# Non-local block and attention on eight cores: the own half of x is kept in SBUF and takes the outputs in place

### What is the reference?

```python
# layer 0: linear non-local block with batch norm
theta_x, phi_x, g_x = 1x1 convolutions of x, 256 -> 128 channels
f  = theta_x @ phi_x / n                    # no softmax
y  = f @ g_x
wy = conv1x1(y, w_w) + w_b                  # 128 -> 256
wy = batchnorm(wy)                          # mean and variance over batch and positions
x  = wy + x
# layer 1: self-attention
theta = conv1x1(x)                          # 32 channels, 4096 queries
phi, g = maxpool2(conv1x1(x))               # 32 and 128 channels, 1024 keys
attention = softmax(theta @ phi, axis=-1)
out = conv1x1(attention applied to g)       # 128 -> 256
return gamma * out + x
```

### Which lines change?

`x_own` (four tiles of own x, 16 KB per partition) is a buffer of its own. The first four `xl` loads go there instead of into the place of the low part; the split reads it and writes the low part to `xs`. `x_own` then serves as the addend of the outputs and as their place, so that `ostage`, `xadd`, the four `xadd` loads and the waits for them and for earlier stores are gone. The four `x_plain` loads of 512 KB become eight of 256 KB. `sww_s` and the key buffers take other places in SBUF.

```diff
+        x_own = sb("x_own", [P, NT, KT, CH])
...
-        ostage = sb("ostage", [P, KT, CH])
...
-        xadd = sb("xadd", [P, 2, KT, CH])
...
         def xl(p):
-            return xl_t[:, p, 1]
+            return x_own[:, p] if p < NT else xl_t[:, p, 1]
...
             for j in range(NC - NT):
-                sp.dma_start(x_plain[:, j], x_v[:, :, (NT + j) * CH:(NT + j + 1) * CH]).then_inc(plain_in[j], 16)
+                for k in range(KT):
+                    sp.dma_start(x_plain[:, j, k], x_v[:, k, (NT + j) * CH:(NT + j + 1) * CH]).then_inc(plain_in[j], 16)
...
-            def load_xadd(t):
-
-                sp.dma_start(xadd[:, t % 2], x_v[:, :, t * CH:(t + 1) * CH]).then_inc(xadd_in[t % 2], 16)
-
-            load_xadd(0)
-            load_xadd(1)
             for t in range(NT - 1):
                 for m in range(KT):
                     sp.wait_ge(y_ev, KT * t + m + 1)
-                    sp.dma_start(out_v[:, m, t * CH:(t + 1) * CH], ostage[:, m]).then_inc(stored[m], 16)
-                if t + 2 < NT:
-
-                    load_xadd(t + 2)
+                    sp.dma_start(out_v[:, m, t * CH:(t + 1) * CH], x_own[:, t, m]).then_inc(stored[m], 16)
...
-                            pe.wait_ge(plain_in[j], 16)
+                            pe.wait_ge(plain_in[j], 16 * KT)
...
             def y_out(t, m):

                 dve.wait_ge(y_mm, KT * t + m + 1)
-                dve.wait_ge(xadd_in[t % 2], 16 * (t // 2 + 1))
-                if t >= 1:
-
-                    dve.wait_ge(stored[m], 16 * t)
-                stt(ostage[:, m], o_bank(t), smc(S_FB + m), xadd[:, t % 2, m], ALU.add, ALU.add).then_inc(y_ev, 1)
+                stt(x_own[:, t, m], o_bank(t), smc(S_FB + m), x_own[:, t, m], ALU.add, ALU.add).then_inc(y_ev, 1)
...
             def y_out_last(h):
                 cols = column_half(h)
                 for m in range(KT):
                     dve.wait_ge(y_mm, KT * (NT - 1) + KT * h + m + 1)
-                    if h == 0:
-                        dve.wait_ge(xadd_in[(NT - 1) % 2], 16 * ((NT - 1) // 2 + 1))
-                        dve.wait_ge(stored[m], 16 * (NT - 1))
-                    stt(ostage[:, m, cols], y_half(h, m), smc(S_FB + m), xadd[:, (NT - 1) % 2, m, cols], ALU.add, ALU.add).then_inc(y_ev, 1)
+                    stt(x_own[:, NT - 1, m, cols], y_half(h, m), smc(S_FB + m), x_own[:, NT - 1, m, cols], ALU.add, ALU.add).then_inc(y_ev, 1)
```

More of the change, by code:

```diff
@@ L133, in nonlocal_then_attention @@
         vt_hi, vt_lo = sb("vt_hi", [P, KT, DV], F32R), sb("vt_lo", [P, KT, DV], F32R)
-        sww_s = sb("sww", [P, KT, DV])
         w1_parts = sb("w1_parts", [P, KT, 4 * D], F32R)
@@ L151, in nonlocal_then_attention @@
         oh, ol = sb("oh", [P, CH], F32R), sb("ol", [P, CH], F32R)
-        ostage = sb("ostage", [P, KT, CH])
+        keyp, key_b, key_h, key_l = sb("keyp", [P, PCH]), sb("key_b", [P, PCH]), sb("key_h", [P, PCH], F32R), sb("key_l", [P, PCH])
+        sww_s = sb("sww", [P, KT, DV])
         y_t = sb("y", [P, NT, 2, CH], F32R)
-        xadd = sb("xadd", [P, 2, KT, CH])
         x_plain = sb("x_plain", [P, NC - NT, KT, CH])
-        keyp, key_b, key_h, key_l = sb("keyp", [P, PCH]), sb("key_b", [P, PCH]), sb("key_h", [P, PCH], F32R), sb("key_l", [P, PCH])
         key_bias = sb("key_bias", [P, 1])
@@ L199, in nonlocal_then_attention @@
         vx_mm, vx_hi, vx_lo = sem("vx_mm"), sem("vx_hi"), sem("vx_lo")
-        xadd_in = [sem(f"xadd_in{i}") for i in range(2)]
         w_mm, w_sum, w_hi, w_lo = sem("w_mm"), sem("w_sum"), sem("w_hi"), sem("w_lo")
@@ L365, in _ @@
                     sp.wait_ge(y_ev, KT * (NT - 1) + KT * h + m + 1)
-                    sp.dma_start(out_v[:, m, (NT - 1) * CH:][:, column_half(h)], ostage[:, m, column_half(h)]).then_inc(stored[m], 16)
+                    sp.dma_start(out_v[:, m, (NT - 1) * CH:][:, column_half(h)], x_own[:, NT - 1, m, column_half(h)]).then_inc(stored[m], 16)
             for m in range(KT):
```

### What does the profiler show before the change?

The page is one execution under the profiler, slowest core; times in us unless marked ns, Lnnn a source line. Parts: engine busy times, 40 slices in busy tenths (PEclk is TensorE's granted clock), DMA queues, the critical chain, the costliest instruction groups (busy, mean ns, idle before and its releaser), DMA issues.

```text
span 184.1 us, 2962 instructions; the slowest of 8 cores (182.0 to 184.1 us)
## 1 busy us (share of the span) xinstructions
PE 170.8 (93%) x1104; PEld 147.4 (80%) x1104; DVE 132.2 (72%) x224; ACT 105.8 (57%) x187; POOL 33.3 (18%) x64
## 2 busy tenths in 40 slices
PE   6599979999999989999999998996989999899991
PEld 2599979999999979999886756784668787688990
DVE  1277359557885699779645598998897999757462
ACT  5265453455916693295336286688998976545210
POOL 2000003000000000000001148000365633653400
PEclk9969999999999999999999999999999999999999
DMA  6899999999999998100391011700000001513313
GB/s 150 249 335 269 324 336 330 327 328 280 298 317 339 300 333 288 43 4 0 68 342 50 0 29 36 235 4 2 2 0 2 0 0 61 168 60 111 117 62 114
DMA packets 12799, 29.04 MB, mean 158 GB/s; under 512 B 1392, under 2 KB 3184, under 8 KB 12784
## 3 DMA queue, kind: packets, MB, share of 16 engines
q1 hardware_dynamic: 12784, 28.85, 49.8%
HBM read 26.42 MB, written 2.10 MB: 155 GB/s over the span
## 4 chain that ended last, share of the span: by engine, by line
PE 56%; DVE 18%; DMA 14%; issue 3%; POOL 2%; ACT 2%; SPq 2%; DVEq 0%; POOLq 0%; ACTq 0%
DMA bgB<-in_bgB 8%; DVE nmax L1258 7%; PE psum L674 7%; PE psum L654 6%; PE psum L656 6%; PE psum L655 6%; PE psum L675 5%; PE psum L676 5%; DMA in_ring<-in_xT 5%; DVE pT L1275 3%; PE psum L919 3%; PE psum L677 3%; PE psum L706 2%; PE psum L711 2%; DVE xT L1119 2%
## 5 line engine op out<-in xcount | busy, mean ns | idle before, releaser
L674 PE MATMUL psum<-xT 128*128 128x258 f32 x128 | 44.5, 348 | 4.1 <-DVE xT L1116 2.3
L1119 DVE TENSOR_TENSOR xT<-in_ring,xT 128x1024 fp32r<-128x1024 f32 x29 | 35.1, 1221 | 14.9 <-ACT xT L491 14.9
L675 PE MATMUL psum<-xT 128*128 128x258 f32 x128 | 37.0, 289 | 0.0
L676 PE MATMUL psum<-xT 128*128 128x258 f32 x128 | 36.7, 287 | 0.0
L491 ACT CAST xT<-in_ring 128x1024 fp32r<-128x1024 f32 x29 | 30.2, 1053 | 10.7 <-DMA in_ring<-in_xT 10.7
L674 PEld LDWEIGHTS psum<-xT 128*128 128x128 f32 x128 | 25.0, 196 | 6.2 <-DVE xT L1116 2.2
L677 PE MATMUL psum<-xT 128*128 128x130 f32 x128 | 29.2, 228 | 0.0
L434 POOL TENSOR_SCALAR pT<-expT 128x1024 fp32r<-128x1024 f32 x16 | 22.3, 1396 | 37.2 <-ACT expT L593 37.2
L675 PEld LDWEIGHTS psum<-xT 128*128 128x128 f32 x128 | 25.2, 197 | 0.1
L1275 DVE TENSOR_TENSOR pT<-expT,pT 128x1024 fp32r<-128x1024 f32 x16 | 20.9, 1304 | 5.8 <-POOL pT L434 5.8
L676 PEld LDWEIGHTS psum<-xT 128*128 128x128 f32 x128 | 24.9, 195 | 0.0
(11 more groups left out here) (197 smaller groups left out, 314.8 us busy)
## 6 DMA issues: line engine op xcount, KB each, us to landing
in_ring<-in_xT SPq DMA_DIRECT2D x29, 512.0 KB, 12.7
xl<-in_x SPq DMA_DIRECT2D x8, 512.0 KB, 12.9
x_plain<-in_x SPq DMA_DIRECT2D x4, 512.0 KB, 7.5
xadd<-in_x SPq DMA_DIRECT2D x4, 512.0 KB, 4.1
in_ring<-in_xT SPq DMA_DIRECT2D x6, 256.0 KB, 6.7
out_y<-ostage SPq DMA_DIRECT2D x6, 256.0 KB, 2.6
out_y<-ostage SPq DMA_DIRECT2D x4, 128.0 KB, 1.9
wgtT<-in_wgtT SPq DMA_DIRECT2D x1, 256.0 KB, 12.6
```

The costliest lines, as they stand in the source:

```text
L674: nc.tensor.matmul(gram_bank(b, GRAM_C)[:, 0:SYMW], own[:, 0:P], own[:, 0:SYMW], start=first, stop=last)
L675: nc.tensor.matmul(gram_bank(b, GRAM_A)[:, 0:SYMW], low[:, 0:P], own[:, 0:SYMW], start=first, stop=False)
L676: nc.tensor.matmul(gram_bank(b, GRAM_B)[:, 0:SYMW], low[:, P:2 * P], own[:, 0:SYMW], start=first, stop=last)
L1119: tt(xT_lo(n), xt_in[:, n % XRING], xT_hi(n), ALU.subtract).then_inc(tr_lo, 1)
```

### What were the times without the change?

| | |
|---|---|
| time, median of 3 | 185.59 us |
| profiled execution: span of the slowest core (core 3) | 184.1 us |
| spans of the eight cores | 182.0 to 184.1 us |
| PE busy | 170.8 us (93%) |
| VectorE busy | 132.2 us (72%) |
| ScalarE busy | 105.8 us (57%) |
| GpSimd busy | 33.3 us (18%) |
| HBM read, written | 26.42 MB, 2.10 MB |
| chain that ended last, shares | PE 56%, DVE 18%, DMA 14% |

### What happened to the run time?

Run time went down by 0.7%.

| | before | changed |
|---|---|---|
| time, median of 20 runs | 185.34 us | 184.22 us |
| ratio to the kernel before, 95% interval | | 0.993, 0.991 to 0.995 |
| the same on a second chip, 23 and 12 runs | 184.91 us | 184.01 us, ratio 0.9957, 0.993 to 0.998 |
| profiled execution, slowest core | 184.1 us | 183.3 us |
| spans of the eight cores there | 182.0 to 184.1 us | 181.5 to 183.3 us |

A forecast was written before the change was run, and what follows sets the result against it. At the end the chain runs through a store that delays the last tile's second addition; in mid-attention other engines set the pace. Sum: 185.6 - 0.6 = 185.0 us, range 184.2 to 186.2.

The forecast's parts named there:

- The wait in the tail: Last output tile, slowest core: without the store wait before the second addition, the last addition starts 0.75 us earlier.
- the size on the other cores: End of the kernel, cores with shorter spans: store returned about when TensorE was ready, gain nearer 0.5 us.
- The total: Whole kernel: 0.6 us less, from 185.6 to 185.0 us; within 1% given 0.85.
- No value for the loads that went: Middle of attention: nothing waits for the four 512 KB loads of x, so their removal gains nothing.
- The eight smaller loads: After the last Gram product: eight issues take about 2.8 us longer, hidden by some 6 us of slack.
- the strongest danger: Plain loads land at 110 us instead of 98, far keys slip 3 us, time 188 us; slower by over 1%: 0.07.
- the last store follows as before: End of the kernel: the last store comes after the last addition as in the kernel before; no size given.

The follow-up runs named there:

- the repeat: The changed kernel run again with nothing edited, beside the kernel before on a second chip: 184.01 us against 184.91 us, ratio 0.9957.

### Why was the prediction right in its mechanism and short in its size?

**The main cause.** The kernel is faster because the last tile's additions no longer wait for the store of the tile ahead. Before, VectorE could add the second piece of the last tile only after a 256 KB store had left the shared staging tile, which took 2.56 us on the slowest core. From ScalarE's first copy of the last tile to the last addition (the tail, below) took 3.86 to 4.11 us on the eight cores before and 3.19 to 3.21 us after, 0.75 us less on the mean. Giving the last tile a staging tile of its own in the kernel before, all loads kept, brought the same 3.20 us and 184.72 us against 185.32 us (ratio 0.9949). Putting the wait back into the changed kernel brought a tail of 3.79 to 3.95 us and 185.03 us (ratio 0.9972).

**The wait in the tail: right, and exact on the core it was read from.** The sum for the slowest core put the last addition 0.75 us earlier. Measured from the same event, that core went from 3.97 to 3.21 us, 0.76 us.

**The step that failed: the size on the other cores.** The prediction gave the cores with the shorter spans about 0.5 us, because there the store "came back about when TensorE was ready", and took 0.6 us for the kernel. They gained 0.67 to 0.90 us. The premise misread the row. On core 0 the profile names TensorE's last product as what ended a gap of 0.57 us, but the second addition needs only the second product. With nothing to hold it, the second addition starts 1.94 to 1.95 us after ScalarE's first copy of the last tile on every core. In the kernel before it started after 2.59 to 2.85 us, just behind the landing of the store at 2.47 to 2.72 us. So the store held all eight cores, by about 0.65 us or more, and what holds the second addition pushes the two behind it as well.

**The total: short by about half.** Forecast was 0.6 us less; measured 1.1 us less between the medians, ratio 0.993, and 0.9 us less in the repeat, ratio 0.9957. The forecast time of 185.0 us was 0.8 us too high; 0.26 us of that is the kernel before, which took 185.34 us over 20 runs and not 185.6 us. In the mean span of the cores, the changed kernel on the second chip gained 0.64 us, the kernel with only the last staging tile 0.74 us and the one that loads own x a third time 0.77 us, each against the kernel before on the same chip. That is the tail's 0.75 us within 0.1 us, so no second cause common to all cores shows. The remaining 0.2 to 0.4 us sits in how much longer than the mean the slowest core is: 0.8 and 0.6 us in the two measurements of the changed kernel, 1.1 and 0.8 us in two sets of runs of the kernel before, but 0.9 to 1.0 us in three other kernels with the same short tail. Nothing ties it to the change, and its cause stays open.

**No value for the loads that went: right as far as the runs tell.** With own x loaded a third time again the kernel took 184.51 us (ratio 0.9935), and the 89.6 us from the first plain load to the last tile were the same in all kernels. One result stays unexplained: with the wait put back, the changed kernel's mean span was still 0.4 us below that of the kernel before (182.29 against 182.69 us).

**The eight smaller loads: right that they hide, wrong about what they do.** The prediction saw in them 2.8 us more of issue time with slack behind it, and as the strongest danger a landing at 110 us instead of 98. The issues took 1.0 us more (3.77 against 2.77 us on core 1), all had landed there by 98.0 us, and the far keys start 18.7 us after the first issue, as before. But the loads are what keeps the gain. With four whole loads instead the kernel took 185.49 us, ratio 0.9995, although the additions ended as early as in the changed kernel. SyncE's program was four loads shorter, and an instruction fetch of queue 14 (one packet of 0.01 MB) moved from 172 to 175 us to 179.8 us or later, among the last stores. The last store was issued 0.4 us later on every core, and on core 1 SyncE's wait for it grew from 1.5 to 2.4 us. With four 6 KB loads added that nothing reads, the fetch was back before 176 us, the issue on time and that wait at 1.5 us; with four whole loads and the four late loads of own x there was no loss either (184.51 us). The sentence "the last store follows as before" held only because the number of loads was kept. The Trainium skill, in "Runtime: NRT & Kernel Launch", section "Instruction fetch mechanics", has each sequencer drive a DMA queue of its own to fetch the next block of its program while it runs this one, and calls the cost mostly hidden. Here it was not hidden: with the fetch among the last stores the span ended 0.5 to 1.3 us later after the last addition, and with it elsewhere it did not.

**What is not shown.** That the fetch is one of SyncE's program, and that the 0.4 us ahead of the last issue are SyncE passing from one block to the next, is inferred: both appear together when four loads go, and go together when four come back. That the late packets queued behind the fetch on one of the DMA engines is inferred from the order: on core 1, 19 packets of the stores moved after 181 us, with the fetch just ahead, and none did with the fetch elsewhere. The trace gives no order by DMA engine here.

### What carries over to other kernels?

A staging buffer that is free all through the steady state can still be late at the very end, where the last tile is cut smaller and its pieces come faster than a store of full size returns; give the last tile a place of its own, and read the gap on every core. Where a row names TensorE as what ended a gap, look whether the waiting instruction needs that product at all; here the store had landed just before. A load taken away from a stage that computation bounds brought nothing that could be measured here, and it changes the length of the issuing engine's program: look where that engine's instruction fetches fall before and after, above all against the last stores. Forecast the gain of a tail wait from the whole group of instructions that it splits (3.95 us from the first copy to the last addition with the wait, 3.20 us without), not from the idle time in front of one instruction.

### What was not expected of the hardware?

- With an instruction fetch of one packet of 0.01 MB among four stores of 128 KB each, the span ended 0.5 to 1.3 us later, core by core (3.19 to 4.01 us against 2.65 to 2.69 us after the last addition). The last issue being 0.4 us later is part of it on every core, and a slower last store the other (2.14 to 2.94 us from issue to landing, against 1.99 to 2.04 us).
- It depends on four instructions of a queue-issuing engine: 182.95 us of median span over the cores without them, 181.8 us with them on the same chip (there as four late loads of 512 KB, which read 2.1 MB more).
- The stretch from the first plain load to the last tile is the same within 0.15 us in all kernels and on all cores (89.54 to 89.68 us), whatever the loads around it; the spread between cores arises before it, in the Gram stage (85.7 to 88.0 us before).
